# New orders of the same work in a cross-attention and FFN kernel, with the FFN weights split late in the first softmax step

### Which function is being tuned?

```python
def _L0_xattn_ref(q_src, k_src, v_src, mask, Wq, Wk, Wv, Wo):
    q = q_src @ Wq.T; k = k_src @ Wk.T; v = v_src @ Wv.T      # split into 16 heads of 32
    logits = jnp.einsum('bhqd,bhkd->bhqk', q, k) / np.sqrt(D_K)
    logits = jnp.where(mask == 0, jnp.float32(-1000000000.0), logits)
    a = jnp.einsum('bhqk,bhkd->bhqd', jax.nn.softmax(logits, axis=-1), v)
    return a @ Wo.T
def _L0_ffn_ref(x, Win, bin_, W1, b1, W2, b2, Wout, bout):
    s = jnp.einsum('btd,dm->btm', x, Win) + bin_              # 64 channels
    h = jax.nn.relu(s[..., None] * W1 + b1)                   # 16 inner units per channel
    g = jnp.einsum('btmh,mh->btm', h, W2) + b2
    return jnp.einsum('btm,md->btd', g, Wout) + bout
x = x + _L0_xattn_ref(_layernorm(x), ctx_1024, ctx_1024, mask, Wq, Wk, Wv, Wo)
x = x + _L0_ffn_ref(_layernorm(x), Win, bin_, W1, b1, W2, b2, Wout, bout)
```

### Which lines change?

No instruction is added or removed, but for where `ffn_weights` stands: it leaves the end of step -1 and goes into step 0, on ScalarE behind `exps(1)` and on VectorE behind `maxima(5)`. All other edits are new orders of the same calls in the fill, loop and drain steps of every engine. In the steps where they apply: SP issues `place_rest` first and `place_wout` between the x transposes 1 and 2 in step 0, and in the loop steps stores the second half before `turn_p(1)`, reloads after it, and turns the last x tile after both h tiles. VectorE takes the x statistics before `key_lows` in step -2, and in the loop does `s_low` and `maxima(7)` before `q_low(3)`. TensorE does `ffn_g(0)` before `ffn_pre(4)`, `logits(2)` before `ffn_g(4)`, `q(1)` between `ffn_out(2)` and `(3)`, `logits(4)` before `pv(1, 0)`, and `logits(6)` before `q(3)`. ScalarE does `q_part` 0 and 1 earlier and `exps` 4 and 5 later. The moves of `reload`, `next_keys` and `next_values` in SP's drain step issue nothing from step 14 on.

```diff
@@ SP, fill_step @@
                 if soft:
-                    place_wout(step)
-                    turn_p(step, 0)
-                    turn_p(step, 1)
-                    next_values(step)
-                    turn_p(step, 2)
-                    turn_p(step, 3)
                     place_rest(step)
...
+                    turn_p(step, 3)
+                if ahead:
+                    turn_x(step, 0)
+                    turn_x(step, 1)
+                if soft:
+                    place_wout(step)
+                if ahead:
+                    turn_x(step, 2)
+                    turn_x(step, 3)
+                if soft:
+                    turn_h(step, 0)
+                    turn_h(step, 1)
+                    next_values(step)
@@ SP, loop_step: the new order from store(0) on @@
+                    store(step, 0)
+                    turn_p(step, 0)
+                    store(step, 1)
+                    turn_p(step, 1)
+                    reload(step, 0)
+                    turn_p(step, 2)
+                    turn_p(step, 3)
+                    reload(step, 1)
...
+                    turn_x(step, 2)
+                    next_values(step)
+                    turn_h(step, 0)
+                    turn_h(step, 1)
+                    turn_x(step, 3)
@@ GpSimd, loop_step @@
                     p_low(step, -4)
+                    p_low(step, -3)
                     divide(step, -2)
-                    p_low(step, -3)
                     divide(step, -1)
...
                     divide(step, 4)
+                    divide(step, 5)
                     back_rstd(step, 0)
-                    divide(step, 5)
...
                     x_low(step, 2)
+                    x_low(step, 3)
...
                     h_low(step, 0)
-                if ahead:
-                    x_low(step, 3)
@@ ScalarE and VectorE, the weights @@
-            def ffn_weights():
+            def ffn_weights(step):
+                if not step.first(0):
+                    return
@@ ScalarE, fill_step @@
                     exps(step, 1)
+                    ffn_weights(step)
...
-                if step.first(-1):
-                    ffn_weights()
@@ ScalarE, loop_step @@
                     relus(step, 5)
+                if back:
+                    p_part(step, -3)
+                if ffn:
                     relus(step, 6)
-                if back:
-                    p_part(step, -3)
...
+                if front:
+                    q_part(step, 0)
                 if soft:
                     p_part(step, 0)
                     exps(step, 2)
                     p_part(step, 1)
                     exps(step, 3)
+                if front:
+                    q_part(step, 1)
...
                 if front:
-                    q_part(step, 0)
-                if soft:
+                    q_part(step, 2)
+                if soft:
+                    a_part(step, 0, 0)
                     exps(step, 4)
-                    exps(step, 5)
...
                     h_normal(step, 3)
+                if soft:
+                    exps(step, 5)
+                if back:
                     h_part(step, 3)
...
+                if ahead:
+                    x_part(step, 2)
                 if back:
                     s_part(step)
...
+                if back:
+                    relus(step, 0)
+                if soft:
                     h_part(step, 0)
-                if back:
-                    relus(step, 0)
@@ VectorE, fill_step @@
                     maxima(step, 0)
+                if ahead:
+                    x_statistics(step, 0)
...
-                if late:
-                    key_lows(step)
-                    wq_lows(step)
...
                     maxima(step, 5)
+                    ffn_weights(step)
                     a_low(step, 0, 0)
...
                     residual(step, 0)
+                if late:
+                    key_lows(step)
@@ VectorE, loop_step @@
                 if soft:
                     h_means(step, 0)
+                if back:
+                    s_low(step)
+                if soft:
+                    maxima(step, 7)
                 if front:
                     q_low(step, 3)
-                if back:
-                    s_low(step)
-                if soft:
-                    maxima(step, 7)
@@ TensorE, loop_step: the new order to pv(1, 1) @@
+                    logits(step, 0)
+                    ffn_g(step, 0)
+                    ffn_pre(step, 4)
+                    ffn_pre(step, 5)
+                    ffn_pre(step, 6)
+                    logits(step, 1)
+                    ffn_pre(step, 7)
+                    logits(step, 2)
+                    ffn_g(step, 4)
+                    q(step, 0)
+                    ffn_out(step, 0)
+                    ffn_out(step, 1)
+                    logits(step, 3)
+                    ffn_out(step, 2)
+                    q(step, 1)
+                    ffn_out(step, 3)
+                    logits(step, 4)
+                    pv(step, 1, 0)
+                    pv(step, 1, 1)
+                    logits(step, 5)
+                    wo(step, 2)
@@ TensorE, drain_step @@
                     logits(step, 3)
+                    logits(step, 4)
                 if ffn:
                     ffn_g(step, 4)
...
                     logits(step, 6)
-                if front:
-                    q(step, 2)
-                if soft:
+                    logits(step, 7)
                     pv(step, 0, 0)
                     pv(step, 0, 1)
```

More of the change, by code:

```diff
@@ L987, in fill_step @@
                     exps(step, 3)
+                    p_part(step, 2)
                 if late:
@@ L1044, in loop_step @@
                 if ffn:
+                    relus(step, 6)
                     relus(step, 7)
@@ L1109, in loop_step @@
                 if soft:
+                    h_part(step, 0)
                     exps(step, 7)
@@ L1483, in drain_step @@
                     a_low(step, 1, 1)
-                if front:
-                    q_low(step, 0)
+                if soft:
+                    maxima(step, 4)
                 if ffn:
@@ L1494, in drain_step @@
                     h_counted(step, 1)
-                if front:
-                    q_low(step, 1)
+                if soft:
+                    maxima(step, 6)
                 if back:
@@ L1775, in loop_step @@
                     pv(step, 0, 1)
+                    logits(step, 6)
                 if front:
```

166 lines of the change are left out of this document (72 added, 94 removed).

### What does the profiler show before the change?

The page is one execution under the profiler, slowest core; times in us unless marked ns, Lnnn a source line. Parts: engine busy times, 40 slices in busy tenths (PEclk is TensorE's granted clock), DMA queues, the critical chain, the costliest instruction groups (busy, mean ns, idle before and its releaser), DMA issues.

```text
span 939.1 us, 16984 instructions
## 1 busy us (share of the span) xinstructions
PE 796.4 (85%) x5778; PEld 377.8 (40%) x5778; DVE 664.4 (71%) x1199; ACT 535.2 (57%) x835; POOL 530.8 (57%) x500
## 2 busy tenths in 40 slices
PE   6865788989979796989989896979899798988666
PEld 5433344443535252434435352444435353534121
DVE  1337687787868686786878785887868687878322
ACT  3354547565665746665665656575666658565512
POOL 6034576756574756656575755666575657565510
PEclk9977889998989897999989897999989898999876
DMA  9413473747766575747576565837476566353711
GB/s 335 114 45 80 100 145 74 152 119 162 147 119 149 124 175 97 166 95 175 123 140 148 122 165 102 163 96 163 123 146 144 123 163 121 72 132 77 140 45 68
DMA packets 329111, 120.90 MB, mean 129 GB/s; under 512 B 316783, under 2 KB 317447, under 8 KB 329019
## 3 DMA queue, kind: packets, MB, share of 16 engines
q1 hardware_dynamic: 328443, 119.09, 57.3%
q10 hardware_dynamic: 576, 0.64, 0.2%
HBM read 22.64 MB, written 16.78 MB: 42 GB/s over the span
## 4 chain that ended last, share of the span: by engine, by line
PE 72%; DVE 10%; ACT 5%; issue 5%; POOL 3%; DMA 3%; SPq 0%; ACTq 0%; POOLq 0%; DVEq 0%
PE tr_banks L1582 17%; PE mm_banks L1582 17%; PE lg_banks L1619 9%; PE mm_banks L1637 7%; PE mm_banks L1683 5%; PE mm_banks L1694 4%; PE lg_banks L1616 3%; ACT inner L955 3%; PE tr_banks L1674 3%; PE mm_banks L1692 2%; DVE qT L1262 2%; PE mm_banks L1574 1%; POOL p_parts L719 1%; DVE probs L1277 1%; DVE row_max L1273 1%
## 5 line engine op out<-in xcount | busy, mean ns | idle before, releaser
L719 POOL TENSOR_TENSOR p_parts<-probs,p_parts 128x616 f16<-128x616 f32 x128 | 172.0, 1355 | 70.0 <-ACT p_parts L935 69.8
L1582 PE MATMUL tr_banks<-xT,wqT 128*128 128x512 f16 x768 | 179.7, 386 | 6.6 <-DMA xT<-x_parts 5.4
L713 POOL TENSOR_TENSOR probs<-probs,row_inv 128x616 f32<-128x616 f32 x128 | 154.3, 1217 | 48.1 <-DVE row_inv L1293 48.1
L1582 PE MATMUL mm_banks<-woT,aT 128*128 128x512 f16 x768 | 171.0, 379 | 1.3 <-DVE aT L1299 0.6
L1619 PE MATMUL lg_banks<-k_blocks,qT 128*128 128x308 f16 x768 | 152.4, 316 | 0.0
L1273 DVE TENSOR_REDUCE row_max<-lg_banks 128x8 f32<-128x616 f32 x128 | 100.8, 787 | 65.6 <-PE lg_banks L1619 65.2
L935 ACT ACTIVATE p_parts<-probs 128x616 f16<-128x616 f32 x128 | 90.5, 712 | 62.8 <-POOL probs L713 56.8
L1277 DVE TENSOR_TENSOR probs<-lg_banks,row_max 128x616 f32<-128x616 f32 x128 | 102.4, 800 | 29.7 <-POOL p_parts L719 19.1
L927 ACT ACTIVATE probs<-probs 128x616 f32<-128x616 f32 x128 | 90.9, 713 | 51.3 <-DVE probs L1277 50.1
L1674 PE MATMUL tr_banks<-s_parts,spread 128*128 128x512 f16 x128 | 58.7, 479 | 70.0 <-ACT inner L955 35.2
L1582 PEld LDWEIGHTS tr_banks<-xT,wqT 128*128 128x128 f16 x768 | 73.7, 99 | 107.4 <-issue 26.3
(11 more groups left out here) (96 smaller groups left out, 995.7 us busy)
## 6 DMA issues: line engine op xcount, KB each, us to landing
xr<-in_x SPq DMA_DIRECT2D x32, 512.0 KB, 4.6
out_x<-xr SPq DMA_DIRECT2D x32, 512.0 KB, 3.1
v_now<-v_blocks SPq DMA_DIRECT2D x6, 384.0 KB, 2.9
pT<-p_parts SPq DMA_TRANSPOSE x128, 3.6
k_blocks<-kT_all SPq DMA_DIRECT2D x32, 38.5 KB, 2.5
pT<-in_L_xattn_Wk SPq DMA_DIRECT2D x1, 1024.0 KB, 8.9
wq_raw<-in_L_xattn_Wq SPq DMA_DIRECT2D x1, 1024.0 KB, 12.9
qT<-in_L_xattn_Wv SPq DMA_DIRECT2D x1, 1024.0 KB, 15.1
```

Source lines behind the costliest of these rows:

```text
L713: pool.tensor_tensor(block_of(k), block_of(k), inv, ALU.mult).then_inc(probs_ready, 1)
L719: pool.tensor_tensor(p_parts[:, k % PS, 1, 0:2 * LW], probs[:, k % 4, :], p_parts[:, k % PS, 0, 0:2 * LW], ALU.subtract).then_inc(p_lowere ...
L1582: last = pe.matmul(bank, stationary(a, c), moving(b, c), start=(n == 0), stop=(n == len(passes) - 1))
```

### How fast was the old version?

| what | value |
|---|---|
| median of three runs | 942.89 us |
| profiled execution | 940.78 us, its span 939.1 us |
| TensorE busy | 796.4 us, 85% of the span |
| VectorE busy | 664.4 us, 71% |
| ScalarE busy | 535.2 us, 57% |
| GpSimd busy | 530.8 us, 57% |
| mean granted clock of TensorE | 0.905 of full |

### What was predicted before the run?

TensorE was taken as the bound, with about 5 us idle per step at the seam; loop -10.8, fill -6 and drain -1.5 sum to -18.3 us, giving 924.6 us (range 917 to 932, outer 912 to 940).

### Faster or slower?

Change in run time: -1.1%.

The changed kernel takes 932.8 us, the median of four runs (930.56 to 934.53). Against the kernel before, run on the same chip (median 944.06), the ratio is 0.9886, 95% interval 0.9854 to 0.9918: 10.8 us faster, between 7.7 and 13.8. I had forecast 924.6 (its own range 917 to 932, the outer one 912 to 940): the time is inside the outer range and just outside the inner one. The profiled execution took 934.53 us, the slowest of the four, its span 932.8. So trace against trace shows only 6.3 us of the change, and the sizes of its parts are taken from the runs further down.

What follows compares the result with a forecast made beforehand.

Steps and rivals of the forecast that it cites:

- a): TensorE, loop: `logits(2)` before `ffn_g(4)` fills the wait for `relus(7)`; 1.06 less a 0.4 stall before `wo(2)`, 0.65 us kept.
- b): VectorE, loop: `s_low` and `maxima(7)` before `q_low(3)`; `ffn_pre(0)` earlier, `ffn_pre(1)` later but hidden by ScalarE; gain 0.1 to 0.2 us.
- c): TensorE, loop: `ffn_g(0)` ahead of `ffn_pre(4)`; worth zero, bounded by 0.4 us either way.
- d): ScalarE and GpSimd, loop: `p_part(-3)` and `p_low(-3)` earlier, `q_part` and `exps` moved; zero, bounds -0.3 to +0.7 us.
- e): SP's queue, loop: `turn_x(3)` behind both `turn_h`, `store(1)` ahead of `turn_p(1)`; zero, with 0.5 us of loss as other end.
- +2.3 at step -2: Fill, VectorE: x statistics ahead of `key_lows` delay the third key product and every later setup step by 2.3 us.
- gains only 2.3: Fill, step 0: SP's `v_blocks` holds the pT transposes, so `pv(0,0)` comes only 2.3 us earlier than 98.92.
- `q(0)` starts near 115: Fill, step 1: x transposes issued earlier let `q(0)` start near 115 instead of 120.39, -5 us.
- Rival F: The fill's gain is lost, 2 us kept, while the loop's gain is had: 928.6 us; 13%.
- one `logits` and a little: Drain, step 15: `logits(4)` moves into the 3.31 us wait before the first `pv`; 1.3 us gained.
- L: The loop gives nothing, the softmax chain holding the step at 51.2 us; only fill and drain gain: 935.4 us; 22%.
- S: Slower: a late `maxima(7)` delays `ffn_pre(1)`, the ReLUs and both `ffn_g` in the loop: 948.0 us; 12%.

Runs made afterwards that it cites:

- e6: The changed kernel with TensorE's `logits(2)` put back behind `ffn_out(1)` in the loop steps: 938.7 us, ratio 0.9968 to the kernel before.
- e9: The changed kernel with VectorE's old loop order `q_low(3)`, `s_low`, `maxima(7)`: 931.7 us, ratio 0.9872 to the kernel before.
- e7: The changed kernel with `q_low(3)` ahead of `maxima(7)` on VectorE and `relus(1)` ahead of `exps(7)` on ScalarE in the loop: 919.1 us, ratio 0.9755 to before.
- e5: The changed kernel with `ffn_pre(4)` ahead of `ffn_g(0)` again in TensorE's loop steps: 934.0 us, ratio 0.9911 to the kernel before.
- e11: The changed kernel with step 0 of the fill reordered on TensorE and ScalarE and `place_rest` cut in three on SP: 927.6 us, ratio 0.9858 to before.
- e8: The changed kernel with the next step's `logits(0)` ahead of `ffn_pre(0)` and `logits(1)` to `(3)` each one place earlier: 948.1 us, ratio 1.007 to before.
- e12: e7 with the fill of e11, the next step's `logits(0)` ahead of `ffn_pre(0)` and `logits(1)` ahead of `ffn_g(0)`: 906.7 us, ratio 0.9626 to before.

### Why was the prediction right, and where it was not?

The time fell within the range, and most forecast mechanisms are in the trace. But 18.3 us were forecast and 10.8 came; each of the three terms was mis-sized, and the drain's surplus of 2.9 hides part of the shortfalls of 4.7 and 3.8.

a) The mechanism is right, and both rows that it rested on came out, 1.06 and 0.32. The size is not: "about 1.0 us of work slides under the wait" was 0.78, and with the gap 0.47 were kept, not 0.65. That e6 loses 0.66 by its means is chance: it leaves the gap in place and has more steps at 0.97. And the gap is not the price of a, but of `logits(4)` moved ahead of `pv(1, 0)`.

b) The step "gain 0.1 to 0.2" failed, though each row came as forecast: `ffn_pre(1)` 2.25 us behind `ffn_pre(0)`, `relus(1)` no later. The text itself said that `relus(1)` starts at about the old time behind `exps(7)`, and so nothing can come through; at equal clock e9 shows 0.05. What I did not see is that the same two rows point to another order of the same instructions, worth 12 us by ratio (e7).

c) Zero, as forecast (e5). d) The text took zero, and yet the sum has a term of 0.1 that no item gives. No run undoes d or e by itself; at equal clock a less the gap is 0.47 and the whole 0.44, so nothing is left over for them. e) Zero: no wait for a DMA stands in the loop's list of waits.

So the steady step gained 0.65 in place of 0.9, and 0.2 of that is clock, which no term had: 0.44 came by the forecast means. Over the eleven steps shown, 0.65 x 9 = 5.8 us, of which the jump steps gave 2.2 back in the profiled execution; by ratio the loop is worth 6.1, 4.7 less than the 10.8 of the sum. That term was mis-sized, by 0.25 a step (3.0 us) and by counting the jump steps like the others.

The fill: +2.3 at step -2 is there in the row (20.93 against 18.7) but mostly not in the time. The old fill began its `q` of step -1 at 57.8 to 60.5, early where the clock rose at 13.1 and 13.4 us, late where it rose at 18.6 and 19.6. The new one began it at 59.1 or 59.2 in nine of the ten traces: there the key product ends at 25.3, held by VectorE, whether the clock rose near 14 or near 18.5. The tenth, e6, rose at 20.1 and began at 61.1. Of the 5.7 us net before `logits(2)` of step 0, 5.5 came (75.29 against 80.77). What failed is the step "gains only 2.3": `pv(0,0)` did not come at 96.6 but at 101.8. I had followed SP's queue alone, and not `q(0)` waiting for x tiles with `logits(4)` behind it, nor `p_part(3)` behind `q_part(1)`. e11 mends these orders and SP's together and gets 95.58; which of the three holds how much was not tried singly. The step "`q(0)` starts near 115" failed with it (123.36). Rival F, 2 us kept, is what the fill did.

The drain: the step "one `logits` and a little", 1.3 us, took `logits(4)` at full clock. Behind the 3.31 us wait it had cost 2.16, and the `pv` behind it 0.5 more; 2.74 were saved there, 1.7 of them because the clock did not fall again, and 4.4 by ratio in all. Where the clock did fall again the step won 1.6 (e6, e8, e12), close to the 1.3, or 0.5 (e9). The last 1.5 are spread and not assigned.

Rivals L and S did not occur: no new DMA wait, no later `relus(1)`. The time lies between F's 928.6 and L's 935.4: the fill did what F says, and the loop gave 6.1 of its 10.8.

### What carries over to other kernels?

A wait that is shortened at the head of a chain brings nothing while the next hand-over waits behind other work: look which instruction each engine of the chain does first, and move them together. Cost an instruction at the clock of its place; the same `logits` took 1.06 us at full clock and 2.16 behind a wait of 3.31 us. Compare steps at equal granted clock, as a mean over both kinds can hide one change in another. And see that a run which undoes an edit undoes all that was counted with it. Before a fill or drain is judged, look at the spread of its start over several executions: here it was larger than the effect.
